# Softmax times values regrouped as (P z) Wvo, P as the moving operand, steps reordered, pair loop written out

## The chip, the cores and the metric

The kernel runs on one core of a Trainium2 chip. The metric is the device time of one execution in microseconds (us). Before the change three runs took 794.98 us (median; 794.28 to 795.33).

## The reference, cut to what matters

Four sequences (B=4) of 512 tokens (S=512) with 128 features pass through 4 heads of 4 layers, 16 (head, layer) pairs in all:

```python
xn = _layernorm(x, g[l], b[l])
q = xn @ wq[l] + bq_[l];  k = xn @ wk[l] + bk_[l];  v = xn @ wv[l] + bv_[l]
scores = jnp.einsum('bqd,bkd->bqk', q, k) * scale
scores = jnp.where(mask3 == 0, NEG_INF, scores)
a = jax.nn.softmax(scores, axis=-1)
o = jnp.einsum('bqk,bkd->bqd', a, v) @ wo[l] + bo_[l]
x = x + o
```

After them come the mean over heads, one attention without weights, and a switch feed-forward layer of 16 experts. That last part, called the tail here, takes the last 100 us and is nearly untouched by the change. All arithmetic of weight in this case is in the 64 units of (pair, sequence).

## The kernel before

Unit n = 4 g + b is pair g on sequence b. Token rows are normalised to z (`normal_z` work, L902, VectorE) with a constant 1 in column 0, so that norm scales and biases can be folded into the weights. Per pair, `fold_1` and `fold_2` make two 128 x 128 matrices: G (in an upper part `g_hi` and a rest `g_lo`) for the scores, and Wvo, the product of value and output weights. For one unit:

- `turn_z` (L390): four transposes on TensorE into the bank XB. ScalarE copies XB to `zh` (rounded) and to `zT` (L659, L660), VectorE forms the rest `zl` (L891).
- `values` (L398): four plain float32 products zT times Wvo, again in XB. ScalarE copies them to `val` (L675), whose column 128 is 1.
- `project` (L407 to L409): G times z, three products of 512 columns into the bank TB. ScalarE makes `th` of it (L681).
- `rough_scores` (L382): four products of 512 columns, one for each block of 128 queries, in turn into the two banks SA. VectorE takes each one's row maxima (`maxima`, L848: a custom instruction and a short one that reads the accumulator into `mcol`).
- `inject` (L416): four small products that put the negated maxima in row 0 of TB. ScalarE copies that row (L668), VectorE makes `tl` (L896).
- `scores` (L356 to L358): three products of 512 columns for each of four blocks of keys, in turn into the two banks SC. ScalarE takes the exponential into `prob` (L642), keys on the partitions, 512 queries along the row.
- `times_values` (L369): for each block of keys four plain float32 products with a piece of `prob` as the stationary operand and `val`, 129 columns, as the moving one. Column 128 sums the softmax denominators. VectorE divides and adds to X (L877, L878, L885).

On each engine the order of instructions is written by hand in its function `step`, and queues are in order. One step works on four units at once: scores and `times_values` of unit s, rough scores of s+1, transposes and values of s+2, statistics further ahead. `fold_1` stands in the step of b=1 and `fold_2` in that of b=2. The step functions run in a hardware loop over pairs 1 to 14, with the other pairs written out.

In the profile, plain float32 products appear as two MATMUL records each (x2048 for 1024 of L369), and the products on `float32r` data, here `scores`, `project` and `rough_scores`, as one.

The rule that matters most below is in `rough_scores(u, c)`: block c waits until the maxima of block c-2 have been taken, since both use the same bank.

Of the kernel before, what the change touches and what calls it, by code (L numbers as in the profile page):

```python
# [42 lines left out]
NU = NG * B  # L43
CAP = int(1.2 * B * S / E)
# [43 lines left out]
def tower(nc, ids, times, mask, type_emb, Wq, bq, Wk, bk, Wv, bv, Wo, bo, ln_scale, ln_bias,  # L88
          final_scale, final_bias, switch_w, switch_b, expert_w, expert_b, const, out):
    with ExitStack() as ctx:  # L90
# [3 lines left out]
        def sem(name):  # L94
# [6 lines left out]
        XB = bank[5]  # L101
        OB = [t[:, 0:258].rearrange("p (c d) -> p c d", c=2) for t in bank[6:8]]
        EW = [XB, XB, bank[2], bank[3]]
# [17 lines left out]
        mask_b = sb("mask_b", [P, B * S], I32)  # L121
# [11 lines left out]
        ids_b = sb("ids_b", [V, B * S], I32)  # L133
        onehot = sb("onehot", [V, B * S])
# [11 lines left out]
        g_hi = sb("g_hi", [P, P], F32R)  # L146
        g_lo = sb("g_lo", [P, P], F32R)
        wvo = sb("wvo", [P, P])
# [5 lines left out]
        z = [sb(f"z{i}", [P, NC, P]) for i in range(2)]  # L154
        zT = [sb(f"zT{i}", [P, S]) for i in range(4)]
# [4 lines left out]
        val = [sb(f"val{i}", [P, NC, P + 1]) for i in range(4)]  # L160
        mcol = sb("mcol", [P, NC], BF16)
        prob = [sb(f"prob{i}", [P, S]) for i in range(NC)]
        rsum = sb("rsum", [P, NC])

        h0 = sb("h0", [P, B, S])
# [4 lines left out]
        x3 = sb("x3", [P, NT, P])  # L170
# [19 lines left out]
        xg = [sb(f"xg{i}", [P, 4, P]) for i in range(2)]  # L190
# [22 lines left out]
        zt_ready, zt_copied, zhi_ready, zlo_ready = map(sem, "zt_ready zt_copied zhi_ready zlo_ready".split())  # L213
        v_ready, v_copied, t_ready, th_ready = map(sem, "v_ready v_copied t_ready th_ready".split())
        sa_ready, max_ready, inj_ready, row_ready, tl_ready = map(
            sem, "sa_ready max_ready inj_ready row_ready tl_ready".split())
        sc_ready, exp_done, av_done, rsum_ready, x_updated = map(
            sem, "sc_ready exp_done av_done rsum_ready x_updated".split())
# [11 lines left out]
        passed = sem("passed")  # L230
# [4 lines left out]
        def unit(g, j, ahead):  # L235

            gg, b = g + (j + ahead) // B, (j + ahead) % B
            if isinstance(gg, int) and not 0 <= gg < NG:
                return None
            return gg, b, gg * B + b  # L240

        def next_pair(g):

            return None if isinstance(g, int) and not 0 <= g < NG - 1 else g + 1

        def last_pair(g):
            return isinstance(g, int) and g == NG - 1

        def at_least(eng, s, n):

            if not isinstance(n, int) or n > 0:
                eng.wait_ge(s, n)

        def apart(eng, s, n):

# [73 lines left out]
        def _(pe):  # L330
# [129 lines left out]
            def step(g, j):  # L460
# [6 lines left out]
                if last: times_values(last, 2)  # L467
# [753 lines left out]
```

## Time and profile before

| what | value |
|---|---|
| runs | 794.28, 794.98, 795.33 us |
| span of the profiled execution | 791.8 us |
| PE busy | 767.9 us, 97% |
| VectorE (DVE) busy | 601.4 us, 76% |
| ScalarE (ACT) busy | 439.4 us, 55% |
| chain that ended last | PE 89%, DVE 9% |

The profiled execution's span goes from its first instruction to its last; the runs' times lie 3.2 us above it (794.98 against 791.8), which is what surrounds the span. The longest line of the chain is L369, `times_values`, with 27%. The matmul bars of a trace overlap, since they are pipelined: what a matmul costs TensorE is the distance from its start to the start of the next one, not its length.

### The profile page before, as it was taken

Reading aid. Unit: us, or ns where it says so; the run is one execution under the profiler, and the core shown is the slowest. Engines: PE = TensorE matmul, PEld = TensorE weight load, DVE = VectorE, ACT = ScalarE, POOL = GpSimd, SP = SyncE. Lnnn points to the kernel's source line nnn. Section 1 sums busy time; section 2 is a strip of 40 time slices with the busy share of each in tenths; the row PEclk is TensorE's granted clock in tenths of the full one; section 3 lists DMA queues with packets and bytes.
Section 4 is the critical chain, followed back from the end, with each engine's and each line's share of the span. In section 5 each row is a group of like instructions: output and inputs, shape, how many; then the busy total and the mean of one; then the engine's idle time right before and its main releaser. Section 6 shows DMA issues by size and latency. Waiting matters only on the chain.

```text
span 791.8 us, 17078 instructions
## 1 busy us (share of the span) xinstructions
PE 767.9 (97%) x5035; PEld 653.5 (83%) x5035; DVE 601.4 (76%) x2251; ACT 439.4 (55%) x783; POOL 141.6 (18%) x275
## 2 busy tenths in 40 slices
PE   4899999999999999999999999999999999989998
PEld 3688888888888888888888888888888888867886
DVE  7978777777777777777777777777777778886896
ACT  2365555555555555555556555555555555556752
POOL 4132211111111111111111111111111108131000
PEclk9999999999999999999999999999999999999999
DMA  6210000000000000000000000000000000000000
GB/s 195 87 47 14 2 15 0 13 0 13 0 13 0 13 0 13 0 13 0 13 0 13 0 13 0 13 0 10 3 1 13 0 0 1 1 1 1 15 20 20
DMA packets 14694, 11.49 MB, mean 15 GB/s; under 512 B 1648, under 2 KB 12464, under 8 KB 14512
## 3 DMA queue, kind: packets, MB, share of 16 engines
q1 hardware_dynamic: 14432, 10.71, 4.4%
q10 hardware_dynamic: 240, 0.52, 0.2%
q8 instruction: 11, 0.18, 0.1%
q14 instruction: 11, 0.09, 0.0%
HBM read 7.02 MB, written 1.05 MB: 10 GB/s over the span
## 4 chain that ended last, share of the span: by engine, by line
PE 89%; DVE 9%; issue 1%; POOL 1%; ACT 0%; DMA 0%; SPq 0%; DVEq 0%
PE bank L369 27%; PE bank L398 9%; PE bank L382 8%; PE bank L358 7%; PE bank L356 7%; PE bank L357 7%; PE bank L390 3%; PE bank L416 2%; PE bank L583 2%; PE bank L584 2%; PE bank L407 2%; PE bank L409 2%; PE bank L408 2%; PE bank L585 2%; PE bank L427 1%; DVE stats L854 1%
## 5 line engine op out<-in xcount | busy, mean ns | idle before, releaser
L369 PEld LDWEIGHTS bank<-val,prob 128*128 128x128 f32 x2048 | 257.9, 191 | 14.1 <-ACT prob L642 0.3
L848 DVE CUSTOM_DVE_ANT_0 bank<-bank,key_mask 128x512 f32<-128x512 f32 x256 | 173.9, 709 | 119.3 <-PE bank L382 119.0
L369 PE MATMUL bank<-val,prob 128*128 128x129 f32 x2048 | 259.3, 275 | 0.0
L642 ACT ACTIVATE prob<-bank,key_bias 128x512 f32<-128x512 f32 x256 | 175.9, 687 | 103.7 <-PE bank L358 94.6
L382 PE MATMUL bank<-zh,th 128*128 128x512 f32 x256 | 117.0, 487 | 1.5 <-ACT th L681 0.8
L356 PE MATMUL bank<-th,zh 128*128 128x512 f32 x256 | 108.8, 425 | 0.0
L681 ACT ACTIVATE th<-bank,some_key 128x512 fp32r<-128x512 f32 x64 | 44.0, 688 | 111.5 <-PE bank L409 111.5
L358 PE MATMUL bank<-th,zl 128*128 128x512 f32 x256 | 101.0, 395 | 0.0
L357 PE MATMUL bank<-tl,zh 128*128 128x512 f32 x256 | 100.6, 393 | 0.0
L1139 POOL TENSOR_TENSOR veps<-mv,eps_in 128x4 f32<-128x4 f32 x64 | 13.0, 203 | 461.4 <-DVE mv L859 461.4
L398 PE MATMUL bank<-wvo,zT 128*128 128x128 f32 x512 | 76.0, 293 | 1.2 <-ACT zT L660 1.2
L885 DVE SCALAR_TENSOR_TENSOR X<-bank,rsum,X 128x128 f32 (+1 forms) x240 | 67.6, 344 | 9.2 <-DVE rsum L878 5.1
L902 DVE TENSOR_SCALAR z<-X,mv,rstd 128x127 f32 (+1 forms) x256 | 74.2, 354 | 0.0
L398 PEld LDWEIGHTS bank<-wvo,zT 128*128 128x128 f32 x512 | 63.6, 195 | 9.1 <-ACT zT L660 1.6
L659 ACT CAST zh<-bank 128x512 fp32r<-128x512 f32 x64 | 37.6, 587 | 57.8 <-PE bank L390 57.8
L1142 POOL TENSOR_TENSOR rstd<-veps,half 128x4 f32<-128x4 f32 x64 | 65.5, 1023 | 6.1 <-POOL veps L1139 2.2
L382 PEld LDWEIGHTS bank<-zh,th 128*128 128x128 f32 x256 | 49.1, 192 | 15.6 <-DVE mcol L848 12.9
L358 PEld LDWEIGHTS bank<-th,zl 128*128 128x128 f32 x256 | 48.1, 188 | 11.1
L854 DVE BATCH_NORM_STATS2 stats<-X 128x6 f32 (+1 forms) x256 | 55.4, 280 | 0.1
L357 PEld LDWEIGHTS bank<-tl,zh 128*128 128x128 f32 x256 | 48.6, 190 | 7.2
L356 PEld LDWEIGHTS bank<-th,zh 128*128 128x128 f32 x256 | 48.7, 190 | 4.3
L896 DVE SCALAR_TENSOR_TENSOR tl<-bank,some_key,th 128x512 fp32r<-128x512 f32 x64 | 47.8, 746 | 5.7 <-ACT th L668 5.7
(163 smaller groups left out, 1043.0 us busy)
## 6 DMA issues: line engine op xcount, KB each, us to landing
X<-X SPq DMA_DIRECT2D x4, 768.0 KB, 3.8
mask_b<-in_mask_BS_i SPq DMA_DIRECT2D x1, 1024.0 KB, 4.5
w_raw<-in_L_tok_Wq SPq DMA_DIRECT2D x16, 64.0 KB
w_raw<-in_L_tok_Wk SPq DMA_DIRECT2D x16, 64.0 KB
w_raw<-in_L_tok_Wv SPq DMA_DIRECT2D x16, 64.0 KB
w_raw<-in_L_tok_Wo SPq DMA_DIRECT2D x16, 64.0 KB
out_h<-acc_out SPq DMA_DIRECT2D x16, 64.0 KB, 1.5
ids_b<-in_x ACTq DMA_DIRECT2D x1, 256.0 KB, 3.4
```

What stands on the lines that cost most here:

```text
L356: pe.matmul(o, zh[b][:, ks], th[b % 2][:, :], start=True, stop=False)
L357: pe.matmul(o, zh[b][:, ks], tl[b % 2][:, :], start=False, stop=False)
L358: pe.matmul(o, zl[b][:, ks], th[b % 2][:, :], start=False, stop=True).then_inc(sc_ready, 1)
L369: mm = pe.matmul(OB[c // 2][:, c % 2, :], prob[kc][:, c * P:(c + 1) * P], val[b][:, kc, :], start=(kc == 0 and c % 2 == 0), stop=(kc == NC ...
L382: pe.matmul(SA[c % 2][:, :], th[b % 2][:, c * P:(c + 1) * P], zh[b][:, :], start=True, stop=True).then_inc(sa_ready, 1)
L398: mm = pe.matmul(XB[:, c * P:(c + 1) * P], zT[b][:, c * P:(c + 1) * P], wvo[:, :], start=True, stop=True)
L642: act.activation(prob[kc][:, :], SC[kc % 2][:, :], ACT.Exp, bias=key_bias[:, b * NC + kc:b * NC + kc + 1]).then_inc(exp_done, 1)
L848: dve.tensor_tensor_reduce(out=sa, in0=sa, in1=key_mask[:, b, :], scale=1.0, scalar=-3e38, op0=ALU.add, op1=ALU.max, accum_out=mcol[:, c:c ...
L854: ins = dve.bn_stats(stats[i][:, c, :], x[:, c * P:(c + 1) * P])
L885: ins = dve.scalar_tensor_tensor(out=xs, in0=OB[c // 2][:, c % 2, 0:P], scalar=rsum[:, c:c + 1], in1=xs, op0=ALU.mult, op1=ALU.add)
L902: ins = dve.tensor_scalar(z[nxt3[1] % 2][:, c, 1:P], X[:, nxt3[0] % H, nxt3[1], c * P + 1:(c + 1) * P], mv[nxt3[1] % 2][:, c, 0:1], rstd[n ...
L1142: pool.tensor_tensor(rstd[i][:, :], veps[i][:, :], half[:, :], ALU.pow).then_inc(rstd_ready, 1)
```

## The change

1. The two products are regrouped. `val` = z Wvo is no longer made for each unit; instead U = z' P is accumulated over the four blocks of keys (`weigh`: four plain float32 products, stationary `z`, moving `prob` with all 512 queries, into one of the banks UB), ScalarE copies U to `us`, and `outputs` multiplies its four pieces by Wvo (129 columns) into the banks SA. Since column 0 of z is 1, row 0 of U holds the softmax denominators, and a 129th column of Wvo, which is the first unit vector, hands them on.
2. `zT` and `val` and their two copies on ScalarE are gone from the steps; `zl` is formed from XB itself; z has five buffers instead of two, G and Wvo have two each.
3. The order of the steps changes on TensorE, ScalarE and VectorE. The folds and the transposes of expert weights go into the UB bank that is free, and the latter are spread over the steps of pairs 1 to 4.
4. The loop over pairs is written out.
5. The weights of a pair are loaded one pair earlier. `mask_b`, `ids_b`, `onehot` and `zT` (of the tail) share memory with other tiles.

```diff
-            def times_values(u, kc):
+            def weigh(u, kc):
                 g, b, n = u
-                at_least(pe, exp_done, NC * n + kc + 1)
+                pe.wait_ge(exp_done, NC * n + kc + 1)
                 if kc == 0:
-                    at_least(pe, x_updated, n)
+                    at_least(pe, u_copied, n - 1)
...
-                for c in range(NC):
-                    mm = pe.matmul(OB[c // 2][:, c % 2, :], prob[kc][:, c * P:(c + 1) * P],
-                                   val[b][:, kc, :], start=(kc == 0 and c % 2 == 0), stop=(kc == NC - 1),
-                                   skip_group_check=True)
-                mm.then_inc(av_done, 1)
+                pe.matmul(UB[n % 2][:, :], z[n % NZ][:, kc, :], prob[kc][:, :], start=(kc == 0),
+                          stop=(kc == NC - 1)).then_inc(weighed, 1)
+
+            def outputs(u):
+                g, b, n = u
+                pe.wait_ge(u_copied, n + 1)
+                at_least(pe, x_updated, n)
+                for c in range(NC):
+                    mm = pe.matmul(OA[c // 2][:, c % 2, :], us[:, c * P:(c + 1) * P], wvo[g % 2][:, :],
+                                   start=True, stop=True)
+                mm.then_inc(o_ready, 1)
...
-            def values(u):
...
+            def step(s):
+                last, now, nxt, nxt2 = (unit(s + a) for a in (-1, 0, 1, 2))
+                if last: weigh(last, 2)
                 if now: scores(now, 0)
-                if last: times_values(last, 2)
+                if nxt: project(nxt)
+                if now: scores(now, 1)
+                if last: weigh(last, 3)
                 if nxt: rough_scores(nxt, 0)
-                if nxt2: turn_z(nxt2)
                 if nxt: rough_scores(nxt, 1)
-                if last: times_values(last, 3)
+                if now: scores(now, 2)
                 if nxt: rough_scores(nxt, 2)
                 if nxt: rough_scores(nxt, 3)
-                if now: scores(now, 1)
...
+                if now: weigh(now, 0)
+                if nxt2: turn_z(nxt2)
                 if nxt: inject(nxt)
-                    values(nxt2)
+                if last: outputs(last)
...
                 if now: scores(now, 3)
-                if now: times_values(now, 0)
-                if now: times_values(now, 1)
-                if nxt2: project(nxt2)
+                if now: weigh(now, 1)
```

On ScalarE:

```diff
+                if last:
+                    act.wait_ge(weighed, NC * (last[2] + 1))
+                    at_least(act, o_ready, last[2])
+                    act.copy(us[:, :], UB[last[2] % 2][:, :]).then_inc(u_copied, 1)
...
                 if nxt2:
-                    at_least(act, zt_ready, nxt2[2] + 1)
+                    act.wait_ge(zt_ready, nxt2[2] + 1)
                     act.copy(zh[nxt2[1]][:, :], XB[:, :]).then_inc(zhi_ready, 1)
-                    act.copy(zT[nxt2[1]][:, :], XB[:, :]).then_inc(zt_copied, 1)
...
-                if nxt2:
-                    at_least(act, v_ready, nxt2[2] + 1)
-                    act.copy(val[nxt2[1]][:, :, 0:P], XB[:, :].rearrange("p (c d) -> p c d", c=NC)).then_inc(v_copied, 1)
```

On VectorE `update(last)` moves from behind the maxima to the end of the step, and `normal_z`, the statistics and, in the steps before unit 0, the mask work move ahead of the maxima.

The place on TensorE that matters below: from the last third of the old softmax product to the maxima's injection, before (bank<-zh,th is a rough score, bank<-K,z a transpose, bank<-val,prob `times_values`, bank<-th,zh and the two behind it a block of scores):

```order
L369 MATMUL bank<-val,prob 128x129 x3
L382 MATMUL bank<-zh,th 128x512 [waits max_ready,th_ready]
L390 MATMUL bank<-K,z 128x128 [waits v_copied,z_ready]
L390 MATMUL bank<-K,z 128x128 x3
L382 MATMUL bank<-zh,th 128x512 [waits max_ready]
L369 MATMUL bank<-val,prob 128x129 [waits exp_done]
L369 MATMUL bank<-val,prob 128x129 x3
L382 MATMUL bank<-zh,th 128x512 [waits max_ready] x2
L356 MATMUL bank<-th,zh 128x512 [waits exp_done]
L357 MATMUL bank<-tl,zh 128x512
```

The same place after (bank<-prob,z is `weigh`):

```order
L365 MATMUL bank<-prob,z 128x512 [waits exp_done]
L387 MATMUL bank<-zh,th 128x512 [waits max_ready,x_updated,th_ready]
L387 MATMUL bank<-zh,th 128x512 [waits max_ready]
L344 MATMUL bank<-th,zh 128x512 [waits exp_done]
L345 MATMUL bank<-tl,zh 128x512
L346 MATMUL bank<-th,zl 128x512
L387 MATMUL bank<-zh,th 128x512 [waits max_ready] x2
L365 MATMUL bank<-prob,z 128x512 [waits w_ready,u_copied,exp_done]
L397 MATMUL bank<-K,z 128x128 [waits zlo_ready,z_ready]
L397 MATMUL bank<-K,z 128x128 x3
L417 MATMUL bank<-negident,mcol 1x128 [waits max_ready]
```

Between rough scores 0 and 1 the four transposes are gone. Between 1 and 2 there was a block of `times_values` and there is now a block of scores. The transposes and a `weigh` stand behind rough score 3.

ScalarE in one step before (from the projection's copy on):

```order
L681 ACTIVATE th<-bank,some_key 128x512 [waits t_ready]
L642 ACTIVATE prob<-bank,key_bias 128x512 [waits av_done,sc_ready]
L659 CAST zh<-bank 128x512 [waits zt_ready]
L660 COPY zT<-bank 128x512
L642 ACTIVATE prob<-bank,key_bias 128x512 [waits av_done,sc_ready] x2
L668 ACTIVATE th<-bank,some_key 1x512 [waits inj_ready]
L675 COPY val<-bank 128x4x128 [waits v_ready]
L642 ACTIVATE prob<-bank,key_bias 128x512 [waits av_done,sc_ready]
```

And after:

```order
L644 ACTIVATE th<-bank,some_key 128x512 [waits t_ready]
L630 ACTIVATE prob<-bank,key_bias 128x512 [waits weighed,sc_ready]
L650 COPY us<-bank 128x512 [waits o_ready,weighed]
L630 ACTIVATE prob<-bank,key_bias 128x512 [waits weighed,sc_ready]
L656 CAST zh<-bank 128x512 [waits zt_ready]
L660 ACTIVATE th<-bank,some_key 1x512 [waits inj_ready]
L630 ACTIVATE prob<-bank,key_bias 128x512 [waits weighed,sc_ready] x2
```

Two copies have gone and one, that of U, has come, which stands right behind the second exponential.

## Rows read from the trace of the kernel before

**Rows 1.** The page's busy time, share of the span and instructions of each engine.
```profile
PE 767.9 (97%) x5035; PEld 653.5 (83%) x5035; DVE 601.4 (76%) x2251; ACT 439.4 (55%) x783; POOL 141.6 (18%) x275
```
**Rows 2.** The page's groups: busy, mean ns of one, idle before, releaser.
```profile
L369 PEld LDWEIGHTS bank<-val,prob 128*128 128x128 f32 x2048 | 257.9, 191 | 14.1 <-ACT prob L642 0.3
...
L642 ACT ACTIVATE prob<-bank,key_bias 128x512 f32<-128x512 f32 x256 | 175.9, 687 | 103.7 <-PE bank L358 94.6
```
**Rows 3.** Timeline of TensorE over one unit: start us, us, engine, line, operation.
```profile
401.60 0.38 PE L416 MATMUL bank<-negident,mcol 128*1 128x128 bf16 x4
...
403.61 1.95 PE L369 MATMUL bank<-val,prob 128*128 128x129 f32 x16
405.31 0.47 PE L407 MATMUL bank<-zh,g_hi 128*128 128x512 f32 x1
...
406.77 1.05 PE L369 MATMUL bank<-val,prob 128*128 128x129 f32 x8
407.58 0.48 PE L382 MATMUL bank<-zh,th 128*128 128x512 f32 x1
407.90 0.60 PE L390 MATMUL bank<-K,z 128*128 128x128 f32 x4
408.26 0.48 PE L382 MATMUL bank<-zh,th 128*128 128x512 f32 x1
408.57 1.05 PE L369 MATMUL bank<-val,prob 128*128 128x129 f32 x8
409.38 0.86 PE L382 MATMUL bank<-zh,th 128*128 128x512 f32 x2
410.08 0.40 PE L356 MATMUL bank<-th,zh 128*128 128x512 f32 x1
...
411.55 0.38 PE L416 MATMUL bank<-negident,mcol 128*1 128x128 bf16 x4
411.86 1.16 PE L398 MATMUL bank<-wvo,zT 128*128 128x128 f32 x8
412.78 0.48 PE L356 MATMUL bank<-th,zh 128*128 128x512 f32 x1
```
**Rows 4.** Timeline of the weight loads: the last rough score's load.
```profile
409.74 0.19 PEld L382 LDWEIGHTS bank<-zh,th 128*128 128x128 f32 x1 [0.19 <-DVE mcol L848]
```
**Rows 5.** Timeline of VectorE over the same unit.
```profile
408.26 0.70 DVE L848 CUSTOM_DVE_ANT_0 bank<-bank,key_mask 128x512 f32<-128x512 f32 x1 [1.82 <-PE bank L382]
...
408.93 0.70 DVE L848 CUSTOM_DVE_ANT_0 bank<-bank,key_mask 128x512 f32<-128x512 f32 x1
409.54 0.14 DVE L848 DVE_READ_ACCUMULATOR2_ANT mcol<- 128x1 bf16 x1
...
410.66 0.73 DVE L848 CUSTOM_DVE_ANT_0 bank<-bank,key_mask 128x512 f32<-128x512 f32 x1
411.31 0.14 DVE L848 DVE_READ_ACCUMULATOR2_ANT mcol<- 128x1 bf16 x1
...
416.10 0.38 DVE L859 BATCH_NORM_AGGREGATE mv<-stats 128x2 f32<-128x6 f32 x4
```
**Rows 6.** Timeline of TensorE in the tail's attention.
```profile
698.92 1.02 PE L524 MATMUL bank<-zT 128*128 128x512 f32 x2
699.78 1.05 PE L512 MATMUL bank<-val,prob 128*128 128x129 f32 x8
```
**Rows 7.** Timeline of ScalarE: the copy behind the transposes.
```profile
408.54 0.59 ACT L659 CAST zh<-bank 128x512 fp32r<-128x512 f32 x1 [0.79 <-PE bank L390]
```
**Rows 8.** One line's instructions: duration ns min/median/max, first and last start us.
```profile
L416 PE MATMUL bank<-negident,mcol x256: 217/218/314, 34.2 to 678.3; 128*1 128x128 bf16 x128
```
**Rows 9.** Timelines of TensorE and VectorE before the first step.
```profile
37.45 0.63 PE L409 MATMUL bank<-zh,g_lo 128*128 128x512 f32 x1
37.88 0.49 PE L356 MATMUL bank<-th,zh 128*128 128x512 f32 x1
...
31.09 0.70 DVE L848 CUSTOM_DVE_ANT_0 bank<-bank,key_mask 128x512 f32<-128x512 f32 x1
```

More of the change, by code:

```diff
@@ L43 @@
 NU = NG * B
+NZ = 5
 CAP = int(1.2 * B * S / E)
@@ L189, in tower @@
         el = sb("el", [P, E, P], F32R)
-        xg = [sb(f"xg{i}", [P, 4, P]) for i in range(2)]
+        xg = z
         acc = [sb(f"acc{i}", [P, P]) for i in range(2)]
@@ L229, in tower, with unit, pair_to_fold, experts_to_turn @@
         pool_chain = sem("pool_chain")
[L230 to L247, printed above, removed]
+        def unit(n):
+            return (n // B, n % B, n) if 0 <= n < NU else None
+        def pair_to_fold(s, j):
+            g = s // B
+            return g + 1 if s % B == j and 0 <= g < NG - 1 else None
+        def experts_to_turn(s):
+            g = s // B
+            return g - 1 if s % B == 2 and 1 <= g <= 4 else None
         def at_least(eng, s, n):
-            if not isinstance(n, int) or n > 0:
+            if n > 0:
                 eng.wait_ge(s, n)
-        def apart(eng, s, n):
-            at_least(eng, s, n)
-            if not isinstance(n, int):
-                eng.sem_inc(passed, 1)
         def run_steps(step):
             def run(eng):
-                for g in (-1, 0):
-                    for j in range(B):
-                        step(g, j)
-                with eng.Fori(1, NG - 1) as g:
-                    for j in range(B):
-                        step(g, j)
-                for j in range(B):
-                    step(NG - 1, j)
-                step(NG, 0)
+                for s in range(-B, NU + 1):
+                    step(s)
             return run
@@ L458, in turn_experts, with step @@
                 mm.then_inc(ew_turned, 1)
-            def step(g, j):
-                last, now, nxt, nxt2 = (unit(g, j, a) for a in (-1, 0, 1, 2))
-                gw = next_pair(g)
-                if j == 2 and gw is not None: fold_2(gw)
-                if isinstance(g, int) and g == NG:
-                    turn_rows(0, "y")
+            def step(s):
+                last, now, nxt, nxt2 = (unit(s + a) for a in (-1, 0, 1, 2))
+                if last: weigh(last, 2)
                 if now: scores(now, 0)
-                if last: times_values(last, 2)
+                if nxt: project(nxt)
+                if now: scores(now, 1)
+                if last: weigh(last, 3)
@@ L645, in step @@
-            def step(g, j):
-                now, nxt, nxt2 = (unit(g, j, a) for a in (0, 1, 2))
-                gw = next_pair(g)
-                if j == 2 and gw is not None:
-                    copy_fold_2(gw)
-                if isinstance(g, int) and (g, j) == (0, 0):
+                act.wait_ge(sc_ready, NC * n + kc + 1)
+                at_least(act, weighed, NC * (n - 1) + kc + 1)
+                bias = key_bias[:, b * NC + kc:b * NC + kc + 1]
+                act.activation(prob[kc][:, :], SC[kc % 2][:, :], ACT.Exp, bias=bias).then_inc(exp_done, 1)
@@ L673, in step @@
[L673 to L682 removed]
+                free = UB[(s - 1) % 2]
@@ L908, in step @@
+            def step(s):
+                last, nxt, nxt2, nxt3, nxt4 = (unit(s + a) for a in (-1, 1, 2, 3, 4))
+                j = s % B
+                if s == -1:
+                    dve.wait_ge(mask_ready, 1)
+                if nxt3: normal_z(nxt3)
+                if s < 0:
                     dve.wait_ge(wave_ready, j + 1)
```

413 lines of the change are left out of this document (208 added, 205 removed).

## The prediction
> **What bounds the kernel now.** I read the page's engine shares first [rows 1]: TensorE is busy 97% of the span, its weight loads 83% beside it, VectorE 76%, ScalarE 55%. A share that high asks for the next view, TensorE's timeline over one unit [rows 3], read by distances from start to start. From one injection (401.60) to the next (411.55) are 9.95 us, and they add up without a hole: injection 0.31, `values` 0.92, scores block 2 0.78, `times_values` of two key blocks 1.70, projection and scores block 0 1.46, a key block 0.81, rough score 0 0.32, transposes 0.36, rough score 1 0.31, a key block 0.81, rough scores 2 and 3 0.70, scores blocks 1 and 3 with what stands before the injection 1.47. This piece holds the hardware loop's jump back (it ends in a step with b=0), so the loop costs nothing that can be seen.
>
> Two prices come out of it. A 512-column product on float32r data costs 0.23 (rough scores, scores, projection), and 0.32 when it follows plain float32; that extra 0.09 belongs to the float32 block ahead, whose last record seems short. So eight records of 129 columns cost 0.81 + 0.09 = 0.90 us, sixteen 1.79, and the softmax product of a unit 1.79 + 0.90 + 0.90 = 3.59 us. Two waits hide in it as well: rough scores 2 and 3 take 0.70 where 0.32 + 0.23 = 0.55 would do, and 1.47 before the injection stands against six products of 0.23 = 1.38. Both are waits for VectorE's maxima [rows 4], 0.24 us in a unit. Thus TensorE decides, with VectorE's maxima just behind it.
>
> **The change, part by part.**
>
> *The products.* `weigh` is four plain float32 products of 512 columns. The tail has this form: one product takes from 698.92 to 699.78, 0.86 us [rows 6]. Four are 3.44 us in place of 3.59: 0.15 us less. `outputs`, 4 products of 129 columns, replaces `values`, 4 of 128: 0.90 against 0.92, nothing. That 24 of 32 weight loads in a unit go is worth nothing by itself: a load lasts 0.19 us [rows 2], yet the records that each have one stand 0.11 apart, so loads already lie behind products. The columns that stream are as many as before. The bounds of a `weigh` product: 0.81 us for eight short records (the cheapest reading of as many columns) and 1.02, the whole bar of the tail's pair; I take 0.86, since that row has the same shape and kind.
>
> The Trainium skill, page "TensorE: Matmul & The Clock Gate", section "Back-to-back issue gap", gives about 131 ns for a matmul of 512 columns in a sustained stream. By it a long moving operand would be far cheaper than four short ones; this trace does not agree, with 0.23 us for each float32r product and 0.43 for each float32 record of that length.
>
> *The order.* This is the larger term. Rough score c may start only when the maxima of block c-2 are taken. With R for the start of rough score 0, the old order gave rough score 2 until R + 1.80 and the third until R + 2.1. Now only rough score 1 and one block of scores stand in between: rough score 1 at R + 0.32, scores block 2 from R + 0.55, and rough score 2 could go at R + 1.24, rough score 3 at R + 1.47, the end at R + 1.70.
> VectorE cannot follow. Its first maximum starts 0.68 after rough score 0 (407.58 to 408.26) [rows 3, 5]. The custom instruction and its accumulator read take 0.61 + 0.14, and the waiting load starts 0.06 behind the read (409.54 + 0.14 = 409.68, load at 409.74) [rows 4, 5]: R + 0.68 + 0.75 + 0.06 = R + 1.49 for rough score 2, 0.25 late. The second maximum, ready in time, follows back to back at R + 1.29; in that case the read ends 0.79 behind its start (410.66 to 411.45), so rough score 3 starts at R + 1.29 + 0.79 + 0.06 = R + 2.14. A product that waited with its load costs 0.34 (409.74 to 410.08). TensorE goes on at R + 2.48 instead of R + 1.70: 0.78 us of waiting.
> The injection's old wait of 0.09 goes: the last maximum starts at R + 2.14 + 0.69 = R + 2.83 and is through at R + 3.68, while `weigh` (0.86) and the transposes (0.44) bring TensorE there only at R + 3.78. That cover is 0.10 us thin; a later maximum would cost one for one.
>
> *The sum for a unit.* 9.95 − 0.15 − 0.24 + 0.78 = 10.34. Adding the pieces themselves (19 float32r products of 0.23, weigh 3.44, transposes 0.44, injection 0.31, outputs 0.90, waits 0.78) gives 10.24. I take 10.29, that is 0.34 more.
>
> *What stays covered.* ScalarE: `th` needs 0.16 + 0.69 + 0.06 = 0.91 us behind the projection, and a block of scores and a `weigh` (1.56) cover it; exponentials last 0.69 each [rows 2] and have a step's third or more. The copy of U (0.59, as the cast of [rows 7]) is due only at `outputs`, some 3 us later; two such copies are saved, off the path. VectorE: after the transposes the cast ends at about R + 4.5, so `zl` starts at R + 4.6 and 5.17 us of work follow, as from 411.31 to 416.48 [rows 5] in another order, until R + 9.8; the next first maximum is due at R + 10.97. So 1.2 us are spare. The folds (15 pairs), the expert transposes and the loads of weights are there before and after, in the same number and length.
>
> *Ends.* From the first injection at 34.2 to the last at 678.3 [rows 8] are 63 distances; the first is short, 62 are full. In the start-up `zl` of unit 0 now stands behind the mask work, the projection behind that, and one more unit's z and statistics ahead of the maxima: VectorE's first maximum was at 31.09 [rows 9]; now zl ends at 31.7, a projection at cold pitch (0.43 a product: 37.45 to 37.88) takes 1.4 and `th` 0.7, so about 34.6, 3.5 us later. Some of it comes back because less stands before step 0; I take +3 us (0 to 5). At the other end the last unit has the copy of U and `outputs` behind it (0.59 + 0.90), but the tail no longer waits for X there and loses two expert subtractions of 0.7 on VectorE: −0.5 (−2 to +2).
>
> Total: 62 × 0.34 = 21, + 3 − 0.5 = 23.5 us. The trace's span of 791.8 becomes 815.3; the runs lie 3.2 above the span, 794.98 in the median, so **818 us**.
>
> **The rivals.**
> A. *Faster: the products decide.* If the maxima did not hold rough scores 2 and 3, a unit would cost 9.95 − 0.15 − 0.24 = 9.56: 62 × −0.39 = −24, + 2.5: 773 us. For it speaks the share of 97% and how small the same waits are now. Against it, that they are small only because 0.81 + 0.36 us of other work stand in the gaps, and this work is moved. The turning point is a wait of 0.39 us in a unit; I get twice that from rows. The skill's 131 ns for 512 columns would make a `weigh` record 0.26 instead of 0.43 and the kernel some 80 us faster still than my sum. Chance together 0.10.
> B. *Slower by more.* A `weigh` with a freshly written moving operand costs 1.02 instead of 0.86: 0.64 a unit, 859 us; or VectorE comes late by more than the 0.10 of cover ahead of the injection, at 0.2 a unit, 830 us. The tail's pair of rows is against the first. 0.09.
> C. *The loop.* Written-out code could be fetched late, or the jump's removal could give something. No row shows either. The skill, page "Runtime: NRT & Kernel Launch", section "Instruction fetch mechanics", holds that a taken branch can cost a fetch stall and straight code does not; by it the loop's end would be worth a gain, and the 9.95 us over the jump, without a hole, show none. Waits and gains that cancel would give 795: 0.03.
>
> **How the numbers follow.** My own case has 0.78: 818 us, itself 808 to 826 (a unit within 0.10 us, which is 6, and the ends within 3). The range of 8 in 10 leaves rival A out and most of B: 805 to 829. A change under 0.2% (1.6 us) can't be told from none. Faster: 0.10; within: 0.03; slower: 0.78 + 0.09 = 0.87.
>
> **What would show it.** In the new trace the injections should stand 10.2 to 10.4 us apart in steps without a fold. The loads of L387 should wait for the maxima (L840) twice in a unit, the first for about 0.25 and the second for about 0.4 us; the injection should hardly wait. TensorE's busy share should fall to about 94%, L365 should have record distances of 0.43, and VectorE should be idle ahead of each first maximum for about 1.2 us. The first injection should come at about 37.5 to 38. I am wrong if the rough scores stand without a wait, if a `weigh` takes 0.6 or 1.0 us, or if the injections are under 10 us apart.

## The result

| | before | after |
|---|---|---|
| runs, median (range) | 794.94 us (794.28 to 795.33) | 828.12 us (827.69 to 828.66) |
| ratio, 95% interval | | 1.0418 (1.0404 to 1.0433) |
| the profiled execution: time and span | 794.98 and 791.8 us | 828.23 and 826.4 us |
| step without a fold, injection to injection | 9.96 us | 10.39 us |
| first injection, first tail scores, in the span | 34.2 and 691.95 us | 37.95 and 724.86 us |

The changed kernel is 33 us (4.2%) slower; 23 were forecast. The page after, its busy shares and two of its groups (line, engine, operation, tiles, count; busy us, mean ns of one; idle time before and what ended most of it), against [rows 1, 2]:

```profile
PE 783.1 (95%) x3499; PEld 522.1 (63%) x3499; DVE 605.4 (73%) x2256; ACT 411.2 (50%) x719; POOL 141.1 (17%) x275
...
L365 PEld LDWEIGHTS bank<-prob,z 128*128 128x128 f32 x512 | 96.5, 188 | 44.6 <-issue 31.2
L387 PEld LDWEIGHTS bank<-zh,th 128*128 128x128 f32 x256 | 48.5, 191 | 93.6 <-DVE mcol L840 61.5
```

The 2048 weight loads of [rows 2] have become 512, and TensorE's share fell by two points, yet the span grew: TensorE waits. The last line says where: the loads of the rough scores (L387) stood idle 61.5 us for VectorE's maxima (L840).

One unit of after on TensorE's timeline (start, duration, engine, line, operation; in brackets the idle time before and its releaser), to be laid beside [rows 3]:

```profile
408.19 1.02 PE L365 MATMUL bank<-prob,z 128*128 128x512 f32 x2
408.64 1.02 PE L387 MATMUL bank<-zh,th 128*128 128x512 f32 x2
409.50 0.40 PE L344 MATMUL bank<-th,zh 128*128 128x512 f32 x1
...
409.97 0.39 PE L346 MATMUL bank<-th,zl 128*128 128x512 f32 x1
410.40 0.49 PE L387 MATMUL bank<-zh,th 128*128 128x512 f32 x1
411.05 0.50 PE L387 MATMUL bank<-zh,th 128*128 128x512 f32 x1 [0.16 <-DVE mcol L840]
411.39 1.02 PE L365 MATMUL bank<-prob,z 128*128 128x512 f32 x2
412.25 0.60 PE L397 MATMUL bank<-K,z 128*128 128x128 f32 x4
412.78 0.39 PE L417 MATMUL bank<-negident,mcol 128*1 128x128 bf16 x4
413.09 1.16 PE L374 MATMUL bank<-wvo,us 128*128 128x129 f32 x8
414.01 0.47 PE L344 MATMUL bank<-th,zh 128*128 128x512 f32 x1
...
423.16 0.38 PE L417 MATMUL bank<-negident,mcol 128*1 128x128 bf16 x4
```

Read by starts. `weigh` lasts from 411.39 to 412.25: 0.86 us. (The record of the product right behind a `weigh` starts too early and is long, as at 408.64; counted back from the scores at 409.50, rough score 0 starts at 409.04, 0.86 behind the `weigh` at 408.19.) Three distances are too long against the 0.23 of an unhindered float32r product: 409.97 to 410.40 (0.43), 410.40 to 411.05 (0.65) and 411.05 to 411.39 (0.34). Their excess is 0.20 + 0.42 + 0.11 = 0.73 us. The loads of the third and fourth rough score, and VectorE between them:

```profile
410.40 0.19 PEld L387 LDWEIGHTS bank<-zh,th 128*128 128x128 f32 x1 [0.47 <-DVE mcol L840]
411.05 0.19 PEld L387 LDWEIGHTS bank<-zh,th 128*128 128x128 f32 x1 [0.47 <-DVE mcol L840]
```
```profile
409.58 0.70 DVE L840 CUSTOM_DVE_ANT_0 bank<-bank,key_mask 128x512 f32<-128x512 f32 x1 [1.14 <-PE bank L387]
410.20 0.14 DVE L840 DVE_READ_ACCUMULATOR2_ANT mcol<- 128x1 bf16 x1
410.20 0.73 DVE L840 CUSTOM_DVE_ANT_0 bank<-bank,key_mask 128x512 f32<-128x512 f32 x1
410.85 0.14 DVE L840 DVE_READ_ACCUMULATOR2_ANT mcol<- 128x1 bf16 x1
```

The first maximum is read at 410.20 + 0.14 = 410.34 and the load goes at 410.40; the second at 410.99, and the load goes at 411.05: 0.06 behind, twice. VectorE was idle for 1.14 us before the first maximum: it was early for its work as a whole and late for the one thing TensorE needed.

**The account of a unit.** The timelines of both kernels close with one formula: unit = 9.66 us + waits with the new product, 9.81 + waits with the old one (its four blocks cost 3.59 where `weigh` costs 3.44). Before: 9.81 + 0.15 = 9.96. After: 9.66 + 0.73 = 10.39. Each experiment below is held against it.

**The account of the span.** From before to after it grew by 34.6 us: 3.7 to the first injection, 2.0 in the distance from it to the second (10.61 against 8.58), 27.4 in the 62 steps to the last injection (62 × 0.43 = 26.7, and some 0.4 in a long step of the last pair), 1.5 behind it. The time around the span shrank from 3.2 to 1.8 us, so the runs differ by 33.2.

### The profile page after: what moved, and what is told of

Read it like the earlier page. It is cut to its first block, busy times and chain, and to the rows that moved or that the text cites. A ratio compares the mean times of both kernels' runs of the same rounds, so it can differ in the third digit from the quotient of the medians.

```text
span 826.4 us, 11533 instructions
## 1 busy us (share of the span) xinstructions
PE 783.1 (95%) x3499; PEld 522.1 (63%) x3499; DVE 605.4 (73%) x2256; ACT 411.2 (50%) x719; POOL 141.1 (17%) x275
## 4 chain that ended last, share of the span: by engine, by line
PE 79%; DVE 17%; issue 2%; ACT 1%; POOL 0%; DMA 0%; DVEq 0%; SPq 0%; ACTq 0%
PE bank L365 26%; DVE bank L840 10%; PE bank L374 8%; PE bank L387 6%; PE bank L344 5%; PE bank L346 5%; PE bank L345 5%; PE bank L397 3%; PE bank L417 2%; PE bank L408 2%; PE bank L570 2%; PE bank L410 2%; PE bank L409 2%; PE bank L571 2%; PE bank L572 2%
## 5 line engine op out<-in xcount | busy, mean ns | idle before, releaser
L365 PE MATMUL bank<-prob,z 128*128 128x512 f32 x512 | 250.7, 592 | 0.0
L840 DVE CUSTOM_DVE_ANT_0 bank<-bank,key_mask 128x512 f32<-128x512 f32 x256 | 172.9, 708 | 100.8 <-PE bank L387 100.8
L387 PE MATMUL bank<-zh,th 128*128 128x512 f32 x256 | 129.9, 548 | 14.8 <-DVE mcol L840 8.5
L344 PE MATMUL bank<-th,zh 128*128 128x512 f32 x256 | 132.4, 517 | 1.6 <-DVE tl L914 1.6
L365 PEld LDWEIGHTS bank<-prob,z 128*128 128x128 f32 x512 | 96.5, 188 | 44.6 <-issue 31.2
L387 PEld LDWEIGHTS bank<-zh,th 128*128 128x128 f32 x256 | 48.5, 191 | 93.6 <-DVE mcol L840 61.5
L909 DVE TENSOR_TENSOR zl<-bank,zh 128x512 fp32r<-128x512 f32 x64 | 44.3, 692 | 72.1 <-ACT zh L656 72.1
L656 ACT CAST zh<-bank 128x512 fp32r<-128x512 f32 x64 | 37.5, 586 | 119.3 <-PE bank L397 119.3
L861 DVE TENSOR_SCALAR z<-X,mv,rstd 128x127 f32<-128x127 f32 x256 | 75.8, 360 | 0.0
L374 PE MATMUL bank<-wvo,us 128*128 128x129 f32 x512 | 74.1, 288 | 0.0
L876 DVE SCALAR_TENSOR_TENSOR X<-bank,rsum,X 128x128 f32<-128x128 f32 x240 | 67.6, 345 | 2.1
L374 PEld LDWEIGHTS bank<-wvo,us 128*128 128x128 f32 x512 | 62.0, 191 | 7.9 <-issue 0.5
L846 DVE BATCH_NORM_STATS2 stats<-X 128x6 f32<-128x128 f32 x256 | 55.3, 279 | 0.1
L397 PEld LDWEIGHTS bank<-K,z 128*128 128x128 f32 x256 | 32.4, 143 | 33.2 <-issue 33.2
```

Of the source, the lines that this page charges most:

```text
L344: pe.matmul(o, zh[b][:, ks], th[b % 2][:, :], start=True, stop=False)
L365: pe.matmul(UB[n % 2][:, :], z[n % NZ][:, kc, :], prob[kc][:, :], start=(kc == 0), stop=(kc == NC - 1)).then_inc(weighed, 1)
L374: mm = pe.matmul(OA[c // 2][:, c % 2, :], us[:, c * P:(c + 1) * P], wvo[g % 2][:, :], start=True, stop=True)
L387: pe.matmul(SA[c % 2][:, :], th[b % 2][:, c * P:(c + 1) * P], zh[b][:, :], start=True, stop=True).then_inc(sa_ready, 1)
L397: mm = pe.transpose(XB[:, c * P:(c + 1) * P], z[n % NZ][:, c, :], ident)
L840: dve.tensor_tensor_reduce(out=sa, in0=sa, in1=key_mask[:, b, :], scale=1.0, scalar=-3e38, op0=ALU.add, op1=ALU.max, accum_out=mcol[:, c:c ...
```

## The experiments

The theory: the grouping costs the time, through two waits for maxima behind rough scores 0 and 1; the product of 512 columns is the cheaper form. The main rival: the product, or something else in the new code, costs it. Four things are taken apart: the waits, the loop, the start and the last pair.

**The old kernel with its loop written out.** Nothing else changed:

```diff
-                for g in (-1, 0):
+                for g in range(-1, NG):
                     for j in range(B):
                         step(g, j)
-                with eng.Fori(1, NG - 1) as g:
...
```

> The kernel before with its loop over pairs written out, nothing else. My theory: the loop's jump cost nothing (9.95 us from injection to injection over it), so 794 to 796 us and the same distances. Rival, written-out code is itself part of the loss (late fetches): 800 us or more, with distances above 9.96. Rival, the jump had a cost: under 792 us.

Measured: 790.67 us (790.12 to 791.0), ratio 0.9954 (0.9937 to 0.997). A unit takes 9.89 us instead of 9.96. Only the waits for maxima are shorter: rough scores 2 and 3 take 0.63 where they took 0.70. TensorE at rough score 0, and VectorE behind it:

```profile
405.68 0.48 PE L377 MATMUL bank<-zh,th 128*128 128x512 f32 x1
```
```profile
406.31 0.70 DVE L843 CUSTOM_DVE_ANT_0 bank<-bank,key_mask 128x512 f32<-128x512 f32 x1 [2.02 <-PE bank L377]
```

The first maximum starts 0.63 behind rough score 0; in the kernel before it was 0.68 (407.58 to 408.26, [rows 3, 5]). That is 0.05 of the 0.07, and it stands in front of the maximum that waits for TensorE. That these make the 0.05 is argued; that the loop does cost 4 us, and in every step rather than at the jump, is shown (steps without a fold 9.95 to 9.97 against 9.88 to 9.90, those with a first fold 10.64 against 10.57). The prediction had looked at the jump.

**Half the maximum.** The masked maximum is taken over 256 of 512 columns, in the written-out old kernel and in the changed one:

```diff
-                    dve.tensor_tensor_reduce(out=sa, in0=sa, in1=key_mask[:, b, :],
+                    dve.tensor_tensor_reduce(out=sa[:, 0:S // 2], in0=sa[:, 0:S // 2], in1=key_mask[:, b, 0:S // 2],
```

> Before, loop written out, and VectorE takes each row's maximum over the first 256 keys alone (the maxima differ, the instruction is about 0.27 us shorter). My theory: only rough score 3's wait of 0.15 us in a unit goes; the 0.09 ahead of the injection stays, since in the kernel after it stands there with the maxima long taken: 9.81 us a unit, about 785 us. Rival, that 0.09 is a wait for the maxima too: 9.72 us, about 780. Rival, the maxima hold nothing: 795.

> The changed kernel with each row's maximum over the first 256 keys alone (about 0.27 us shorter an instruction). My theory: the two waits for the maxima in a unit (0.20 and 0.53 us by distances) go nearly whole: 10.39 becomes about 9.66 us a unit, 828 becomes about 783 us. Rival, the loss lies in the products (long moving operand, changes between float32 and float32r) or in the written-out code: at most 10 us come back, 818 or more.

Measured: old 783.88 us (782.69 to 784.27), a unit 9.80, close to the 785 and 9.81 expected; changed 793.17 us (792.64 to 794.03), a unit 9.85. The changed kernel gives back 35 us, 0.54 a unit, and the written-out old one 7, 0.09 a unit. This is the strongest evidence for the theory: the same cut on an engine that is 73% busy is worth five times as much in the one order as in the other. The expectation of 783 us for the changed kernel was missed by 10. Its timeline says why:

```profile
401.26 0.39 PE L346 MATMUL bank<-th,zl 128*128 128x512 f32 x1
401.49 0.81 PE L387 MATMUL bank<-zh,th 128*128 128x512 f32 x2
402.14 1.02 PE L365 MATMUL bank<-prob,z 128*128 128x512 f32 x2
```

Rough scores 2 and 3 still take 0.65 instead of 0.46, so waits are left. A maximum of 256 columns lasts 0.43 and not half of 0.70. The second one's read ends at 401.74, and the load of rough score 3 goes at 401.80, 0.06 behind it as before; from that load to the next product are again 0.34 instead of 0.23. 9.66 + 0.19 = 9.85.

**Other work between the rough scores.** The changed kernel in the order rough 0, transposes, rough 1, first `weigh`, rough 2 and 3, scores 2 and 3:

```diff
                 if nxt: rough_scores(nxt, 0)
+                if nxt2: turn_z(nxt2)
                 if nxt: rough_scores(nxt, 1)
-                if now: scores(now, 2)
+                if now: weigh(now, 0)
                 if nxt: rough_scores(nxt, 2)
                 if nxt: rough_scores(nxt, 3)
...
+                if now: scores(now, 2)
+                if now: scores(now, 3)
                 if nxt: inject(nxt)
```

> The changed kernel with another order of TensorE's step alone (ScalarE's cast of zh moved ahead of the third exponential to match): transposes between rough scores 0 and 1, weigh of key block 0 between 1 and 2, both remaining blocks of scores between rough score 3 and the injection, outputs and weigh 1 behind it. No work is removed. My theory: all maxima lie behind other work, a unit costs 9.6 to 9.7 us, 780 to 786 us in all, less than before. Rival, the products are dearer than I count: the waits go but the unit stays at 10 us or more, 800 us or more. Rival, new waits on the row of maxima (inject to tl to the next scores) take their place: 9.9 to 10.2 us.

Measured: 791.84 us (790.6 to 792.74), ratio 0.9968 (0.9956 to 0.9979), a unit 9.77:

```profile
407.74 0.79 PE L387 MATMUL bank<-zh,th 128*128 128x512 f32 x1
...
409.04 1.02 PE L365 MATMUL bank<-prob,z 128*128 128x512 f32 x2
409.49 1.14 PE L387 MATMUL bank<-zh,th 128*128 128x512 f32 x2
410.48 0.40 PE L344 MATMUL bank<-th,zh 128*128 128x512 f32 x1
```

From `weigh` to the scores 1.44 us, where 0.86 + 0.46 = 1.32 would do: 0.12 of waiting is left, and 9.66 + 0.12 = 9.78. All 36 us between this run and the changed kernel are order (on TensorE, with one cast moved on ScalarE to match). The time lies 6 us above the top of the expectation of 780 to 786: 62 × 0.07 = 4 of them because a unit takes 9.77 and not 9.7 at most, and start and end keep their new cost (the first injection comes at 38.5 us).

**The transposes alone.** Of that order only the transposes' move:

> The changed kernel with one step moved: the transposes of z (0.36 us) stand between rough score 0 and rough score 1 instead of behind the product that follows rough score 3. Theory (rough scores 2 and 3 wait because VectorE needs 1.49 us behind the start of rough score 0 and 0.85 more per further maximum): the moved piece fills idle time once, in front of rough score 1. The first maximum does not come sooner, so rough score 2 still goes at R + 1.49, but rough score 1's maximum is no longer ready ahead of time, and the third still stands 0.85 behind it; the transposes themselves leave the path, so 0.2 to 0.3 us a unit are saved less whatever the injection then waits for: 10.10 to 10.30 us a unit, 812 to 823 us. Rival 1 (the 0.4 us a unit over the kernel before are the float32 product's price and not waits): nothing changes, 10.39 us a unit and 828 us. Rival 2 (any wait removed comes back whole at the injection, since the last maximum is now due first): 10.39 us a unit too, but with idle time ahead of the injection instead of ahead of the rough scores; the idle rows tell the two rivals apart.

Measured: 813.41 us (813.36 to 813.54), ratio 1.0237 (1.0221 to 1.0252), a unit 10.16, both inside the expectation.

```profile
403.98 0.91 PE L387 MATMUL bank<-zh,th 128*128 128x512 f32 x2
404.72 1.02 PE L365 MATMUL bank<-prob,z 128*128 128x512 f32 x2
405.88 0.38 PE L417 MATMUL bank<-negident,mcol 128*1 128x128 bf16 x4
```
```profile
404.38 0.19 PEld L387 LDWEIGHTS bank<-zh,th 128*128 128x128 f32 x1 [0.44 <-DVE mcol L840]
405.88 0.20 PEld L417 LDWEIGHTS bank<-negident,mcol 128*1 128x1 bf16 x4 [0.97 <-DVE mcol L840]
```

Rough scores 2 and 3 now take 0.74 (0.28 too long), and the injection is the second place to wait: 1.16 behind `weigh` where 0.86 + 0.09 would do, 0.21 too long. 9.66 + 0.28 + 0.21 = 10.15. Of the 0.73 us of waiting at the rough scores 0.45 went, and 0.21 of that came back at the injection, so 0.36 us of other work moved into the right gap saved 0.24: rival 2 was half right. The gaps are one chain of four maxima; work must stand in all of them.

**The old products in the new grouping.** The cell that was still missing, in the written-out old kernel:

```diff
                 if last: times_values(last, 2)
+                if last: times_values(last, 3)
                 if nxt: rough_scores(nxt, 0)
-                if nxt2: turn_z(nxt2)
                 if nxt: rough_scores(nxt, 1)
-                if last: times_values(last, 3)
+                if now: scores(now, 1)
                 if nxt: rough_scores(nxt, 2)
                 if nxt: rough_scores(nxt, 3)
-                if now: scores(now, 1)
+                if nxt2: turn_z(nxt2)
...
```

ScalarE's order follows, and scores block 3 stands ahead of `values`.

> The kernel before, with its loop written out and its old products (values per key block, then four times 129 columns), but with the changed kernel's grouping: the last key block's product stands ahead of rough score 0, the transposes of z behind rough score 3, and only rough score 1 and one block of scores are left ahead of rough score 2. ScalarE's order follows (exponential 1 ahead of the casts, exponential 3 ahead of the copy of the values, scores block 3 ahead of values). Theory (the order costs the time, through two waits for maxima, and not the float32 product of 512 columns): the waits of 0.72 us a unit appear here too in place of the 0.17 of the written-out kernel, so the unit goes from 9.89 to 10.4 to 10.55 us (the injection may wait 0.07 more, since only 1.13 us of work stand between rough score 3 and it), and the kernel takes 823 to 832 us. Rival (the new product as the moving operand is what made a unit longer, and the order only moved waits about): the unit stays under 10.0 us and the kernel under 800.

Measured: 857.47 us (856.96 to 857.67), ratio 1.0792 (1.0776 to 1.0809). A unit takes 10.55:

```profile
411.80 0.39 PE L353 MATMUL bank<-th,zl 128*128 128x512 f32 x1
412.24 0.49 PE L377 MATMUL bank<-zh,th 128*128 128x512 f32 x1
412.89 0.50 PE L377 MATMUL bank<-zh,th 128*128 128x512 f32 x1 [0.16 <-DVE mcol L843]
413.23 0.60 PE L385 MATMUL bank<-K,z 128*128 128x128 f32 x4
415.08 0.91 PE L422 MATMUL bank<-fold_t,w_raw 128*128 128x128 f32 x6 [1.26 <-ACT zT L656]
```

The same three long distances as in after: 0.44, 0.65 and 0.34, an excess of 0.74, and 9.81 + 0.74 = 10.55. So the waits belong to the grouping, with either product. The total lies 25 us over its expectation for two reasons. The fifteen steps with a first fold take 12.7 us (in the written-out kernel 10.57), since the fold needs the bank of the transposes, which now stand right ahead of it, and waits 1.26 us for ScalarE's copies (last row): 1.5 us more than the grouping costs elsewhere, some 22 in all. It is a fault of this experiment's order, and it touches those steps only. The other 4 us are three of these steps that take 13.6 to 13.8, each with 0.4 to 0.6 in the step behind. There the granted clock of this execution fell, around TensorE's wait for the fold, through which it held in the other twelve; it was 0.50 from 280 to 282 us, the level of 1.2 GHz, and its products stood 0.42 us apart:

```profile
280.58 0.63 PE L352 MATMUL bank<-tl,zh 128*128 128x512 f32 x1
281.00 0.63 PE L353 MATMUL bank<-th,zl 128*128 128x512 f32 x1
```

The four cells of order and product, by plain unit:

| | old product | new product |
|---|---|---|
| other work between the rough scores | 9.89 | 9.77 |
| grouped as in after | 10.55 | 10.39 |

Down a column the order costs 0.62 to 0.66 us a unit; along a row the product gives 0.12 to 0.16. The orders of a row are alike in what stands between the rough scores and not step for step the same, and the new product brings its copies and its `outputs` with it, so the 0.12 to 0.16 are those of the whole form.

**The start.** The steps ahead of unit 0, with VectorE's maxima, `zl` and `tl` ahead of the next z, its statistics and the masks, and the projection a step sooner:

```diff
+                if s < 0: keys_and_rest(nxt, nxt2)
                 if nxt3: normal_z(nxt3)
...
+                if s >= 0: keys_and_rest(nxt, nxt2)
...
-                if nxt: project(nxt)
+                if nxt and s >= 0: project(nxt)
...
                 if now: weigh(now, 1)
+                if s == -2: project(nxt2)
```

> The changed kernel with only its two steps ahead of the first unit reordered: VectorE's maxima, zl and tl stand ahead of the next z, its statistics and the masks, and the projection of unit 0 is one step earlier. Theory (the start-up's loss of 3.75 us to the first injection is the order of VectorE's work there): the first injection comes 3 to 4 us sooner, at 34 to 35 us instead of 37.95, the unit stays at 10.39, and the kernel takes 824 to 825 us. Rival (the start is held by loads of weights and tokens, or by the cold pitch of the products, 0.43 us each until about 45 us, which then only lasts one part of a step longer): the first injection moves by less than 1 us, or it moves and the second injection stays at 48.6 us, and the kernel stays at 827 to 828 us.

Measured: 828.87 us (826.48 to 829.5), no gain in the median. In the trace the first injection does come 3.3 us sooner (34.7), the second only 1.9 (46.7), and that execution, the quickest of its four, has 826.48 us. What was put off stands in front of the next unit's maxima, and TensorE waits for them there:

```profile
44.30 0.49 PE L387 MATMUL bank<-zh,th 128*128 128x512 f32 x1 [1.72 <-DVE mcol L844]
```

Theory and rival each had half of it. The four executions spread over 3 us in the order of their mean granted clocks: 826.48 us at 0.998, 828.34 at 0.996, 829.39 and 829.50 at 0.994. So the 1.9 us may well be real and hidden in the median by the clock; why the clock fell more often in some executions stays open.

**The last pair.** In after one step near the end is 11.70 us long, with this on VectorE, and this on GpSimd:

```profile
682.51 5.31 DVE L861 TENSOR_SCALAR z<-X,mv,rstd 128x127 f32<-128x127 f32 x4
687.74 0.68 DVE L840 CUSTOM_DVE_ANT_0 bank<-bank,key_mask 128x512 f32<-128x512 f32 x1
```
```profile
681.12 2.64 POOL L1150 TENSOR_TENSOR h<-h,X 128x512 f32<-128x512 f32 x2
...
685.10 2.64 POOL L1150 TENSOR_TENSOR h<-h,X 128x512 f32<-128x512 f32 x2
```

Four instructions of z take 5.31 us together instead of 1.10, while GpSimd adds up heads (from 681.12 to 687.7). The experiment holds GpSimd's head sums back until the last z is made:

```diff
                 if s // B == NG - 1:
+                    if s % B == 0:
+                        pool.wait_ge(z_ready, NU)
                     head_sums(s % B)
```

> The changed kernel, except that GpSimd's sums over heads for the last sequences wait until VectorE has made its last z. Theory (at the last pair VectorE's four z instructions take 1.33 to 1.44 us each instead of 0.34 because GpSimd works on float32 tiles in SBUF at that time, and the maxima behind them come late): the z instructions there are back at 0.34, the one step of 11.70 us is back at 10.4, and 1 to 1.3 us are saved, 826.8 to 827.2 us. Rival (VectorE's instructions there are long for a reason of their own, such as what they read): they stay long, the step stays at 11.7, the time at 828.

Measured: 826.73 us (826.36 to 827.26), 1.4 less. The same place:

```profile
682.24 1.10 DVE L861 TENSOR_SCALAR z<-X,mv,rstd 128x127 f32<-128x127 f32 x4
686.15 0.70 DVE L840 CUSTOM_DVE_ANT_0 bank<-bank,key_mask 128x512 f32<-128x512 f32 x1 [2.81 <-PE bank L387]
```
```profile
683.41 1.30 POOL L1150 TENSOR_TENSOR h<-X 128x512 f32<-128x512 f32 x1 [7.82 <-DVE z L861]
```

1.10 us again, the step is 10.39, and VectorE waits for TensorE and no longer the other way round. The theory holds. Not all of it was lost by the change: the kernel before has the same place, and there too a step without a fold takes 10.84 instead of 9.96, since the transposes wait for z:

```profile
660.06 4.59 DVE L902 TENSOR_SCALAR z<-X,mv,rstd 128x127 f32<-128x127 f32 x4
```
```profile
664.71 0.66 PE L390 MATMUL bank<-K,z 128*128 128x128 f32 x4 [0.83 <-DVE z L902]
```

So 0.9 of the 1.3 us lay in the old kernel as well, and 0.4 came with the change.

**All together.** The spread order, the early start and the gate:

> The order of the run with the products spread between the rough scores (9.77 us a unit, 791.8 us), with the start of unit 0 and the gate on GpSimd of the two runs beside it. Theory: the float32 product of 512 columns is the cheaper form by 0.12 us a unit once nothing waits for maxima, and what it lost was the start (3 to 4 us) and the last pair's step (0.4 to 1 us): 786 to 788.5 us, below the 790.7 us of the kernel before with its loop written out and 0.8 to 1.1% below the kernel before. Rival (the start cannot be brought forward): 791 to 792 us, no better than the written-out kernel before.

Measured, with five runs: 787.68 us (787.11 to 789.03), ratio 0.9916 (0.9903 to 0.993), inside the expectation, and the fastest here of the kernels that compute everything: 0.8% below the kernel before and some 3 us below its written-out form. One step more of the early order:

```diff
-                if s < 0: keys_and_rest(nxt, nxt2)
+                if s <= 0: keys_and_rest(nxt, nxt2)
```

> The run with the spread order, the early start and the gate on GpSimd, with one more step (the first unit's own) that has VectorE's maxima, zl and tl ahead of the next z and statistics. Theory (in the early-start runs the first distance of 12.0 us instead of 10.6 holds a new wait of 1.0 to 1.7 us for the maxima of unit 1, because the z and the statistics put off from the step before stand ahead of them): that wait goes, the second injection comes at 45.4 to 45.9 us instead of 46.66, and the kernel takes 786.3 to 787 us. Rival (the work put off is only pushed one step further and waits again there, since VectorE is busy 76% of the time and has 1.2 us spare in a unit): the distances 1 and 2 together stay at 21.6 us and the time at 787.7 us.

Measured: 790.27 us (788.25 to 790.88), ratio 0.9946 (0.9932 to 0.9959): no gain. The second injection comes at 45.1 as hoped, and the next distance grows from 9.57 to 11.85, so that the two together take 22.25 us instead of 21.65:

```profile
54.48 0.50 PE L387 MATMUL bank<-zh,th 128*128 128x512 f32 x1 [1.72 <-DVE mcol L844]
```
```profile
50.69 1.83 DVE L865 TENSOR_SCALAR z<-X,mv,rstd 128x127 f32<-128x127 f32 x4 [1.44 <-POOL rstd L1147]
```

The rival was right, and was even too kind by 0.6 us. (The medians lie 2.6 us apart, but three of these five executions had a mean granted clock of 0.996; at 0.998 it is 788.25 and 788.43 us against 787.68 and 788.02.) The put-off z and statistics only move one step further, with the same 1.72 us of waiting. The second row says what most of that is: with two z and their statistics behind each other, VectorE stands idle for 1.44 us until GpSimd has made `rstd` of the statistics just taken (1.40 us at 41.17 in the run with the early start alone). So it is less VectorE's work that comes due than a round trip through GpSimd that the old place of z had covered. That TensorE's wait would shrink to some 0.3 us without it is an estimate, 1.72 − 1.44, and no run tests it.

## Why the prediction came out as it did

The sign and the mechanism were right, and the time lay in the range, near its upper end. Step by step:

- *`weigh` at 0.86 us, both ends unlikely*: right (411.39 to 412.25), and with it the −0.15 a unit. Rival B's price of 1.02 never appears.
- *Two waits for maxima, 0.78 us, in place of the old order's*: right in place, in the 0.06 behind the read and nearly in size (0.73). The walk through VectorE's maxima, with their start, their length and the read, is the step that carried the forecast. Its two parts were 0.25 and 0.53, and 0.20 and 0.53 came; the 0.05 is what the written-out code gives back, since the 0.68 to the first maximum was read inside the loop and is 0.63 outside it. Half the maximum and the four cells show it.
- *The injection's wait of 0.09 goes*: this term was mis-sized. The 0.09 is not a wait. In the written-out old kernel with half maxima the last maximum has long been taken when the injection is due (its read ends at 403.97, the load goes at 404.59), and the load of the injection still stands idle 0.36 us with no wait behind it, 63 times. That line's own view (duration, first and last start; who ended its idle time, us and times):

```profile
L411 PEld LDWEIGHTS bank<-negident,mcol x256: 79/83/84, 33.7 to 667.1; 128*1 128x1 bf16 x128
...
  issue: 22.7, 63
```

  In that kernel the distance ahead of the injection is 0.32 (404.28 to 404.60), the same as in the kernel before (411.23 to 411.55). Going over to the one-row product costs 0.09, and the old wait to be saved was 0.15 a unit, not 0.24. With 0.15, the top-down sum is 9.95 − 0.15 − 0.15 + 0.73 = 10.38, against 10.39 measured.
- *The bottom-up sum of 10.24, and with it the value of 10.29 between the two*: it lacked 0.09 twice. `outputs` take 0.92 + 0.09 in after (413.09 to 414.01, and a next product of 0.31), exactly what `values` took, and the sum had 0.90 for them; and the going over to the injection was in no piece (412.25 to 412.78 are 0.53 for the transposes, where it had 0.44). 10.24 + 0.11 + 0.09 − 0.05 for the waits = 10.39. The middle of the two sums was worse than the upper one alone. 62 × 0.10 = 6 of the 10 us that were missed.
- *Start-up +3 us*: 5.8 came. The first injection at 37.95 is as forecast (37.5 to 38); what was missed is the step behind it. TensorE at this point:

```profile
40.09 0.79 PE L344 MATMUL bank<-th,zh 128*128 128x512 f32 x1 [1.55 <-DVE tl L914]
...
41.54 0.63 PE L408 MATMUL bank<-zh,g_hi 128*128 128x512 f32 x1
41.97 0.63 PE L409 MATMUL bank<-zl,g_hi 128*128 128x512 f32 x1
```

  Products stand 0.43 apart, as at 37.45 in [rows 9], but there the short pitch of 0.23 had come by 38.2, while here it comes only at some 45: nine products at 0.20 more are 1.8 us, about the 2.0 by which the distance to the second injection grew; that they alone make it is argued. The windows of the profile put the granted clock at 1.00 for this stretch, the level of 2.4 GHz, in both kernels, though the products stand as far apart as where the grouped run's record shows the level of 1.2 GHz. So the record of the clock doesn't show this pitch and the distances do. The Trainium skill, page "TensorE: Matmul & The Clock Gate", section "Wait — 56ns, not 53.3ns?", gives 426.7 ns from start to start for 512 columns while the array is cold (and 215.7 once warm); by the distances these rows agree with its cold figure. Before this stretch TensorE had been idle 1.55 us for `tl`, which the old order covered with `values` and the projection.
- *The tail −0.5 us*: +1.5 came, inside the bounds given; why is not shown. In turn the runs lie only 1.8 us above the span after and not 3.2, which hid 1.4 of what was missed.
- *The loop costs nothing that can be seen* (and with it rival C's zero): the step that failed outright, by 4 us, and hidden in the result, since the change took the loop away too; against the written-out old kernel, 790.7 us, the change costs 37 us and not 33. That the unit closes over the jump was a true reading of one place. The cost sat in the waits of all places, which the prediction had read as VectorE's own speed.
- *Rival A*: the case without waits would be 9.66 a unit and not 9.56. The spread order comes within 0.12 of it, so the case existed; it needed an order other than this change's.

## What to carry to other kernels

A step that looks like filler between a producer and the engine that answers it is cover, and its worth is its length in that gap: walk each gap with the other engine's start, length and read-out before regrouping for longer instructions. Before putting work of an engine off, look for a round trip through a third engine that its old place covered. Price a wait by a run or a row in which the wait can't exist; what is left then is the instruction's own cost. And what a loop costs is to be looked for in its steps' waits, and not only at its jump.

## What the hardware did that I had not expected

- GpSimd's additions on float32 tiles in SBUF (1.3 us each) stretched VectorE's z instructions from 0.34 to 1.33 us and more: 5.31 us for four instead of 1.10, and 1.10 again once they were held apart. VectorE's update of X (L876), which reads PSUM for one operand, kept its 1.13 us beside them; in the kernel before `zl` (L891), which reads SBUF for both, took 1.10 instead of 0.68 there. The Trainium skill, page "SBUF — State Buffer", section "Who interferes with whom", says that a `tensor_scalar` in a two-port mode and a GpSimd instruction exclude each other for a whole instruction; the durations here, each about one GpSimd addition long, agree. The kernel before has it too, with 4.59 us for its four.
- Going over from a product on all rows to the injection's one-row bf16 product costs 0.09 us with nothing to wait for (0.32 from start to start behind scores, where 0.23 is the pitch, and 0.53 behind the four transposes, where 0.44 had been counted).
- Inside the hardware loop VectorE's first maximum started 0.68 us behind the start of its product, in the same code written out 0.63.
